# The turn between chunks of a memory recurrence: floors summed in PSUM, near slopes read from PSUM, base products one step sooner

### Which function is being tuned?

```python
def _ln2(M):
    mu = jnp.mean(M, axis=(-2, -1), keepdims=True)
    var = jnp.mean((M - mu) ** 2, axis=(-2, -1), keepdims=True)
    return (M - mu) * jax.lax.rsqrt(var + EPS_LN)

def step(M, kv):
    k_t, v_t = kv
    v_pred = jnp.einsum('bf,bfd->bd', k_t, M)
    surprise = jnp.linalg.norm(v_t - v_pred, axis=-1, keepdims=True)
    delta = k_t[:, :, None] * v_t[:, None, :]
    M = M + eta_c[None, :, None] * surprise[:, :, None] * delta
    return (_ln2(M), None)

M, _ = jax.lax.scan(step, M0, (kT, vT))
...
mem_out = jnp.einsum('btf,bfd->btd', q, M)
```

### What was edited?

- The constants of the 15 later floors are scaled by ScalarE (`floors`), added to the bank by TensorE, and come to `level` with the products in one copy. VectorE no longer makes these floors for chunks after the first.
- Products, floors and variance columns move to bank 5 (`p_q_var`, 48 columns); the first product and floor alone (2 columns) are in bank 2.
- Near slopes: the table's slopes, the variance columns and the spread are summed in bank 7; only row 0 is copied to SBUF, and VectorE's first turning of the slopes reads the others from the bank. Far slopes get their variance columns by matmul too.
- The memory is scaled at steps 4, 5, 7, 8 in place of 5, 7, 8, 9; ScalarE's copies for the next chunk's base products move one step sooner (`vv_next` five), one VectorE product goes to step 12 and the other to the start of step 13 (both were at the end of step 13).

```diff
     NEAR, BY_PE = 8, 6
-    MEM_STEPS = (5, 7, 8, 9)
+    MEM_STEPS = (4, 5, 7, 8)
     RHO_STEP = 2
...
             lin = sb("lin", [P, CH], scope=A)
+            floors = sb("floors", [B, CH], scope=A)
             w_diag = sb("w_diag", [B, BY_PE, B], scope=A)
...
-        p_and_var = banks[7][0:B, 8 * CH:10 * CH].rearrange("p (a j) -> p a j", a=2)
+        p_q_var = banks[5][0:B, 8 * CH:11 * CH].rearrange("p (a j) -> p a j", a=3)
+        first_slopes = banks[5][0:B, 12 * CH:13 * CH]
+        near_slopes = banks[7][0:B, 8 * CH:8 * CH + NEAR * NU].rearrange("p (t u) -> p t u", t=NEAR)
+        p_q_first = banks[2][0:B, 0:2].rearrange("p (a j) -> p a j", a=2)
+
+        def three(ap, rows):
+            n = rows.stop - rows.start
+            return ap[:, rows].unsqueeze(2).to_broadcast([P, n, 3])
...
+            def of_var(out, rows):
+                for b in range(B):
+                    pe.matmul(out, pick[:, B - 1 - b:2 * B - 1 - b], three(prods[:, b, 2, :], rows), start=False, stop=False)
+
             def far_rows(c):
...
                 if c >= 1:
-                    pe.matmul(far.rearrange("p (t u) -> p t u", t=CH - NEAR)[:, :, 0:CH - NEAR - 1], of_sequence[:, :],
-                              spread[:, NEAR:CH, NEAR + 1:CH], start=False, stop=False)
+                    far_3d = far.rearrange("p (t u) -> p t u", t=CH - NEAR)
+                    pe.matmul(far_3d[:, :, 0:CH - NEAR - 1], of_sequence[:, :], spread[:, NEAR:CH, NEAR + 1:CH], start=False, stop=False)
+                    of_var(far_3d[:, :, CH - NEAR - 1:], slice(NEAR, CH))
+                    pe.matmul(far_3d[:, :, CH - NEAR - 1:], of_sequence[:, :], three(turns[:, 2, :], slice(NEAR, CH)), start=False,
+                              stop=False)
                 for u in range(BY_PE):
...
                     pe.wait_ge(slope_parts, parts_of(c) + 1)
-                    pe.matmul(banks[5][0:B, 0:NEAR * CH], of_sequence[:, :], spread[:, 0:NEAR, :].rearrange("p t u -> p (t u)"),
-                              start=True, stop=True).then_inc(slope_out, 1)
+                    pe.wait_ge(slope_ready, 2 * c + 1)
+                    pe.matmul(first_slopes, of_sequence[:, :], spread[:, 0, :], start=True, stop=True).then_inc(slope_out, 1)
+                    pe.matmul(near_slopes[:, 1:NEAR, 0:CH], of_sequence[:, :], spread[:, 1:NEAR, :], start=False,
+                              stop=True).then_inc(slope_out, 1)
                 if c < NCH - 1:
...
                         pe.matmul(banks[0][of(b), 0:CH], vT_all[:, c, b, :], qg[:, b, 0:CH], start=True, stop=False)
+                    pe.wait_ge(vv_kept, 2 * c + 2)
                     pe.wait_ge(squared, c + 1)
                     pe.wait_ge(prods_made, c + 1)
                     for b in range(B):
-                        pe.matmul(banks[2][0:B, 0:2 * CH], pick[:, B - 1 - b:2 * B - 1 - b],
-                                  prods[:, b, 0:2, :].rearrange("p a j -> p (a j)"), start=(b == 0), stop=False)
-                        m = pe.matmul(p_and_var, pick[:, B - 1 - b:2 * B - 1 - b], prods[:, b, 0:3:2, :], start=(b == 0), stop=False)
+                        pe.matmul(p_q_first, pick[:, B - 1 - b:2 * B - 1 - b], prods[:, b, 0:2, 0:1], start=(b == 0), stop=False)
+                    for b in range(B):
+                        m = pe.matmul(p_q_var, pick[:, B - 1 - b:2 * B - 1 - b], prods[:, b, :, :], start=(b == 0), stop=False)
+                    pe.wait_ge(tab_in[1 - half], landed(c + 1))
+                    pe.matmul(near_slopes, ident[0:B, 0:B], slope[:, 1 - half, 0:NEAR, 1:NR:2], start=True, stop=False)
+                    of_var(near_slopes[:, :, CH:NU], slice(0, NEAR))
                     m.then_inc(base_done, 1)
...
                     m.then_inc(kv_prods_done, 1)
+                    pe.wait_ge(floors_made, c + 1)
+                    pe.matmul(p_q_var[:, 1, 1:CH], ident[0:B, 0:B], floors[:, 1:CH], start=False, stop=False)
                     pe.wait_ge(turned, c + 1)
-                    pe.matmul(banks[2][0:B, 0:2 * CH], of_sequence[:, :], turns[:, 0:2, :].rearrange("p a j -> p (a j)"), start=False,
-                              stop=True).then_inc(products_done, 1)
-                    pe.matmul(p_and_var, of_sequence[:, :], turns[:, 0:3:2, :], start=False, stop=True).then_inc(products_done, 1)
+                    pe.matmul(p_q_first, of_sequence[:, :], turns[:, 0:2, 0:1], start=False, stop=True).then_inc(products_done, 1)
+                    pe.matmul(p_q_var, of_sequence[:, :], turns[:, :, :], start=False, stop=True).then_inc(products_done, 1)
+                    pe.matmul(near_slopes[:, :, CH:NU], of_sequence[:, :], three(turns[:, 2, :], slice(0, NEAR)), start=False, stop=False)
             pe.wait_ge(w_rows_made, NCH)
...
-                def clamp(u, p):
-                    q, tau_u = level[:, 2 * u + 1:2 * u + 2], tau[:, u:u + 1]
+                def clamp(u, p, q):
+                    tau_u = tau[:, u:u + 1]
                     dve.wait_ge(tau_made, n0 + u)
...
                     s = slope[:, half, u + 1:end, 2 * u + 3:NR:2]
+                    s_old = s
+                    if u == 0 and c >= 1:
+                        dve.wait_ge(slope_out, 3 * c)
+                        s_old = near_slopes[:, 1:NEAR, 1:NU]
                     j0, nt, nu = Z_TILES[u // GROUP]
                     first = Z_AT[u // GROUP] + (u - j0) * nt * nu
                     z = now[0:B, half, first:first + nt * nu].rearrange("p (t u) -> p t u", t=nt)[:, u + 1 - j0:end - j0, u - j0:nu]
-                    counted(stt(s, z, w[:, 0, u:u + 1], s, ALU.mult, ALU.add))
+                    counted(stt(s, z, w[:, 0, u:u + 1], s_old, ALU.mult, ALU.add))
...
-                p_0, minus_q = level[:, 0:1], level[:, 1:2 * CH:2]
                 if c >= 1:
-                    lin_at = done
-                    p_0, minus_q = banks[2][0:B, 0:1], banks[2][0:B, CH:2 * CH]
                     dve.wait_ge(products_done, 2 * c - 1)
                     dve.wait_ge(rescaled, c)
-                counted(stt(level[:, 1:2], const_now[:, 0, 0:1], level[:, TAU_SQ[1]:TAU_SQ[1] + 1], minus_q[:, 0:1],
-                            ALU.mult, ALU.add))
-                if c >= 1:
+                    lin_at = done
+                    counted(stt(level[:, 1:2], const_now[:, 0, 0:1], level[:, TAU_SQ[1]:TAU_SQ[1] + 1], banks[2][0:B, 1:2],
+                                ALU.mult, ALU.add))
                     dve.wait_ge(scan_chain, lin_at)
                     spread_out(0, NEAR, 0)
-                dve.wait_ge(scan_chain, done)
-                clamp(0, p_0)
-                counted(stt(level[:, 3:2 * CH:2], const_now[:, 1:CH, 0], level[:, VAR:VAR + 1], minus_q[:, 1:CH], ALU.mult,
-                            ALU.add))
-                if c == 0:
+                    dve.wait_ge(scan_chain, done)
+                    clamp(0, banks[2][0:B, 0:1], level[:, 1:2])
+                    dve.wait_ge(slope_ready, 2 * c)
+                    carry_eps(-1)
+                else:
+                    counted(stt(level[:, 1:2], const_now[:, 0, 0:1], level[:, TAU_SQ[1]:TAU_SQ[1] + 1], level[:, 1:2],
+                                ALU.mult, ALU.add))
+                    dve.wait_ge(scan_chain, done)
+                    clamp(0, level[:, 0:1], level[:, 1:2])
+                    counted(stt(level[:, 3:2 * CH:2], const_now[:, 1:CH, 0], level[:, VAR:VAR + 1], level[:, 3:2 * CH:2], ALU.mult,
+                                ALU.add))
                     dve.sem_inc(slope_ready, 1)
-                dve.wait_ge(scan_chain, done)
-                carry_eps(-1)
-                dve.wait_ge(slope_ready, 2 * c + 1)
+                    dve.wait_ge(scan_chain, done)
+                    carry_eps(-1)
                 add_square(0, done)
...
                         far_at = done
+                    if t == CH - 3 and c < NCH - 1:
+                        stt(prods[:, :, 2, :], qg[:, :, CH:2 * CH], -2.0 / (F * D), v_next, ALU.mult, ALU.mult).then_inc(prods_made, 1)
                     add_linear(t)
...
                     carry_eps(t)
-                    clamp(t + 1, level[:, 2 * t + 2:2 * t + 3])
+                    clamp(t + 1, level[:, 2 * t + 2:2 * t + 3], level[:, 2 * t + 3:2 * t + 4])
                     square_at = done
-                    if t == CH - 3 and c < NCH - 1:
+                    if t == CH - 4 and c < NCH - 1:
                         dve.wait_ge(old_kept, c + 1)
                         v_next = vT_all[:, c + 1, :, 0:CH]
                         stt(prods[:, :, 0, :], qg[:, :, 0:CH], 2.0, v_next, ALU.mult, ALU.mult)
-                        stt(prods[:, :, 2, :], qg[:, :, CH:2 * CH], -2.0 / (F * D), v_next, ALU.mult, ALU.mult).then_inc(prods_made, 1)
                     add_square(t + 1, square_at)
...
                 if c >= 1:
+                    const_now = now[0:B, half, Z_W + K_W:TAB_W].rearrange("p (u k) -> p u k", k=3)
+                    act.wait_ge(tab_in[half], landed(c))
```

(30 more changed lines are left out.)

### What does the profiler show before the change?

The page is one execution under the profiler, slowest core; times in us unless marked ns, Lnnn a source line. Parts: engine busy times, 40 slices in busy tenths (PEclk is TensorE's granted clock), DMA queues, the critical chain, the costliest instruction groups (busy, mean ns, idle before and its releaser), DMA issues.

```text
span 1472.8 us, 30013 instructions
## 1 busy us (share of the span) xinstructions
PE 1125.4 (76%) x8846; PEld 735.7 (50%) x8846; DVE 1017.2 (69%) x5160; ACT 830.5 (56%) x2661; POOL 415.7 (28%) x555
## 2 busy tenths in 40 slices
PE   7998998998998997146566665566656666589996
PEld 3665665665666775123333333333333333268995
DVE  3555555555536554689999999999999999854444
ACT  3565565565642442156666666666666666634652
POOL 3775676675743000010000000000000000014304
PEclk9999999999999998555555555555555555589999
DMA  4000000000000111360000000000000000002311
GB/s 181 1 2 1 2 1 1 2 1 1 2 8 1 40 40 40 68 198 9 9 7 9 9 9 10 7 9 9 8 10 7 10 9 8 3 1 64 92 48 51
DMA packets 54994, 36.32 MB, mean 25 GB/s; under 512 B 31392, under 2 KB 50728, under 8 KB 54064
## 3 DMA queue, kind: packets, MB, share of 16 engines
q1 hardware_dynamic: 52336, 30.94, 7.4%
q0 software_dynamic: 1536, 3.15, 0.7%
q10 hardware_dynamic: 960, 0.31, 0.2%
HBM read 18.91 MB, written 13.97 MB: 22 GB/s over the span
## 4 chain that ended last, share of the span: by engine, by line
DVE 41%; PE 12%; issue 4%; ACT 1%; DMA 1%; SPq 1%; DVEq 0%; ACTq 0%; POOLq 0%; POOL 0%
DVE level L1253 13%; DVE partial L1253 8%; DVE slope L1253 6%; DVE step_w L1253 5%; DVE y L1253 5%; PE bank L1041 2%; PE bank L1056 2%; PE bank L1001 2%; PE bank L1012 2%; PE bank L887 1%; PE bank L893 1%; DVE prods L1253 1%; DVE xw L1534 1%; DVE x_rows L1253 0%; DVE tab L1250 0%
## 5 line engine op out<-in xcount | busy, mean ns | idle before, releaser
L503 POOL TENSOR_SCALAR probs<-probs,row_stats 128x512 f32<-128x512 f32 (+3 forms) x256 | 273.5, 1083 | 146.3 <-DVE row_stats L1266 146.2
L1757 ACT ACTIVATE probs<-masked,row_stats 128x512 f32<-128x512 f32 (+3 forms) x256 | 141.5, 554 | 167.9 <-DVE row_stats L1159 167.1
L1874 ACT ACTIVATE w<-level,y 4x2 f32<-4x2 f32 x512 | 151.7, 296 | 140.8 <-DVE y L1253 122.3
L546 POOL TENSOR_SCALAR w_diag<-ident,w 4x4 f32<-4x4 f32 x192 | 57.9, 302 | 608.9 <-ACT w L1874 595.3
L1886 ACT ACTIVATE tau<-w,partial,slope 4x1 f32<-4x1 f32 x480 | 185.1, 386 | 52.3 <-DVE partial L1253 9.8
L859 PE MATMUL bank<-kg_all,mem 64*128 64x32 f32 x248 | 59.2, 400 | 107.0 <-ACT mem L1858 107.0
L1253 DVE SCALAR_TENSOR_TENSOR level<-slope,w,partial 4x36 f32<-4x36 f32 (+15 forms) x512 | 119.8, 234 | 22.0 <-ACT w L1874 1.4
L1253 DVE SCALAR_TENSOR_TENSOR slope<-now,w,slope 4x80 f32<-4x80 f32 (+14 forms) x512 | 131.5, 257 | 0.6 <-issue 0.4
L1253 DVE SCALAR_TENSOR_TENSOR partial<-now,step_w,level 4x36 f32<-4x36 f32 (+15 forms) x512 | 116.8, 228 | 19.3
L1159 DVE CUSTOM_DVE_ANT_0 masked<-bank,mask 128x512 f32<-128x512 f32 (+3 forms) x256 | 114.9, 486 | 8.3 <-PE bank L623 7.3
L623 PE MATMUL bank<-qk_pair 64*128 64x256 f32 (+3 forms) x512 | 107.2, 496 | 13.2 <-DVE row_stats L1159 12.4
(11 more groups left out here) (324 smaller groups left out, 2360.4 us busy)
## 6 DMA issues: line engine op xcount, KB each, us to landing
scratch_gram<-gram SPq DMA_DIRECT2D x3, 768.0 KB, 4.1
weights<-in_W SPq DMA_DIRECT2D x2, 1024.0 KB, 12.4
gg_rows<-scratch_g SPq DMA_DIRECT2D x128, 4.0 KB, 1.6
gg_rows<-scratch_gm SPq DMA_DIRECT2D x128, 4.0 KB, 1.6
vv_rows<-scratch_vt SPq DMA_DIRECT2D x128, 8.0 KB, 1.7
weights<-in_we SPq DMA_DIRECT2D x1, 2048.0 KB, 8.7
spare<-in_we SPq DMA_DIRECT2D x1, 2048.0 KB, 13.3
scratch_y<-vT_all SPq DMA_DIRECT2D x8, 256.0 KB, 2.4
```

Source lines behind the costliest of these rows:

```text
L503: pool.tensor_scalar(probs[:, i % SLOTS, hh, 0:W], probs[:, i % SLOTS, hh, 0:W], row_stats[:, i % 8, hh, 2:3], None, ALU.mult).then_inc(pr ...
L546: pool.tensor_scalar(w_diag[:, u, :], ident[0:B, 0:B], w[:, 0, u:u + 1], None, ALU.mult).then_inc(diag_made, 1)
L1757: act.activation(probs[:, i % SLOTS, hh, 0:W], masked[:, i % 2, hh, 0:W], ACT.Exp, bias=row_stats[:, i % 8, hh, 0:1], scale=-1.0, accum_ou ...
L1874: act.activation(w[:, :, t:t + 1], level[:, 2 * t + 1:2 * t + 2].unsqueeze(1).to_broadcast([B, 2, 1]), ACT.Sqrt, bias=y[:, t:t + 1], scale ...
```

### How fast was the old version?

| what | value |
| --- | --- |
| median of 3 runs | 1476.15 us (1473.19 to 1477.16) |
| profiled execution, its own time / its span | 1474.59 us / 1472.8 us |
| busy over the span | PE 1125.4 us (76%), DVE 1017.2 us (69%), ACT 830.5 us (56%), POOL 415.7 us (28%) |
| chain that ended last, by engine | DVE 41%, PE 12%, issue 4%, ACT 1% |
| granted TensorE clock, mean | 0.743 of full speed |
| slices of the recurrence (about the 18th to the 34th of 40) | DVE 9 tenths or more, ACT 6, PE 5 or 6, clock 5 tenths |

### What did the forecast say?

VectorE's own order and its hand-overs to ScalarE were taken to bound the 31 turns between chunks. The terms summed to 31 x (-0.25 - 0.12 + 0.05) = -9.9 us, giving 1466 us, with a range of 1461 to 1473.

### Did it help?

Change in run time: -1.1%.

The changed kernel takes 1459.16 us (median, 1458.07 to 1461.3) against 1474.67 us for the kernel before; the ratio is 0.9893, 95% interval 0.9876 to 0.9911. By the ratio that is 15.8 us less (0.0107 x 1474.67), between 13.1 and 18.3 us; the two medians lie 15.5 us apart. The forecast was 1466 us, with a range from 1461 to 1473, so the kernel is faster than the range allowed.

What follows compares the result with a forecast made beforehand.

Steps and rivals of the forecast that it cites:

- The floors would give 0.25 us per turn: Start of a chunk: the carry can start where VectorE's 15 floors stood, 0.25 us off VectorE per turn.
- The start of a chunk would give no more than that: First clamp to first partial, at each of 31 turns: the whole term is -0.25 us per turn.
- Both the floors and the copy of the near slopes had to shrink: Start of a chunk: ScalarE's copy and the partial both end at 918.76, so both must shrink for 0.25 us to count.
- The products would give 0.12 us per turn: End of a chunk: two base products cost the chain 0.27 us; one moves into a wait, about -0.12 us per turn.
- Step 4 would lose 0.02 us to the memory copy: ScalarE at step 4: a memory copy beside the copy of the scale, charged 0.02 us per turn.
- The longer base block would cost 0.03 us per turn: TensorE's base block: starts about 0.9 us sooner, may take some 0.8 us longer; charged 0.03 us per turn.
- The rival of a slower kernel: TensorE's longer base block and far-slope matmuls make the state product over 0.5 us late, about 1481 us; slower 0.05.

### Why was the prediction right in direction and too small?

The kernel became 15.8 us faster (ratio 0.9893, 0.9876 to 0.9911), and the forecast was 10 us. The main cause is the start of a chunk: the stretch from the first weight of a chunk to the second fell from 1.719 to 1.386 us, 0.333 us at each of 31 turns, 10.3 us. It fell because VectorE lost two things that stood between the first clamp and the first partial, the making of the 15 floors and a wait, and because ScalarE's copy of row 0 came soon enough for VectorE to use the time.

The forecast was 0.32 us per turn, and 0.486 us were found. Two terms were mis-sized: the start of a chunk by 0.083 us and step 4 by 0.075 us, together 4.9 us over 31 turns. Behind most of both is the same thing, a second wait ahead of one operation, which the prediction put at nothing: 0.069 us each.

- **The floors would give 0.25 us per turn: right in size.** With the floors made by VectorE again in the changed kernel, that stretch grew by 0.258 us and the kernel took 1468.01 us (ratio 0.9950). The Trainium skill, VectorE: DVE Perf Modes, section Rules for kernel authors, advises for chained VectorE operations to cut the count of operations, not the semaphores; the first half agrees with this 0.258 us.

- **The start of a chunk would give no more than that: the first step that failed.** The prediction took the 0.31 us between the carry's start (918.21) and the partial's (918.52) as given. With one wait, the partial starts 0.23 us behind the carry (910.05 to 910.28 in the changed kernel). The other 0.08 us came of a second wait ahead of the partial, for a copy of ScalarE's that was long done; the change dropped it. Put back alone, it added 0.069 us per turn. 0.258 + 0.069 = 0.327 us, against 0.25 us forecast and 0.333 us found. The Trainium skill, VectorE: DVE Perf Modes, section The DRAIN you can't avoid, says that a semaphore after each of eight chained copies costs nothing extra. That is one semaphore per operation, which no run here sets against none; a second wait on one operation, as here, is not what it measured.

- **Both the floors and the copy of the near slopes had to shrink: right.** The prediction read that the copy ends when the partial does (918.76), but not who waits for it. It is not ScalarE's own next work, tau: with an added copy of 112 columns ahead of tau, tau started 0.20 us later and nothing changed (1.388 us, ratio 0.9897). What needs the copy is VectorE's second `level` of the chunk, which reads row 0 of it. With the floors off VectorE and the wait gone, but all 8 rows summed and copied as before, VectorE sat idle for 0.22 us on the copy, the stretch was 1.643 us, and the kernel took 1467.26 us (ratio 0.9945). So the floors and the wait give 0.070 us with the whole copy and about 0.33 us with row 0 alone.

- **The products would give 0.12 us per turn: right, by two errors that cancel.** The prediction read 0.27 us in the chain as the cost of two products, and charged about half for the one that stays there. In truth the two together cost 0.15 us (1.200 against 1.050 us for that step), since the first fits into the gap between step_w and partial, where VectorE waits for its own result. One alone costs 0.03 us there, and the other 0.01 us in its new gap; the step that now has both grew by 0.030 us. Net 0.120 us. The Trainium skill, VectorE: DVE Perf Modes, in The DRAIN you can't avoid with its pointer to Two Vector instructions with no wait between them, lets a next operation that nothing holds start early. This trace agrees, with 0.13 us from y to step_w (909.79 to 909.92) though each lasts 0.20 us.

- **Step 4 would lose 0.02 us to the memory copy: the second step that failed, wrong in sign.** It gained 0.055 us. Before, ScalarE waited for its own copy of the scale, and that wait stood beside the wait for y ahead of the next w, which came 0.29 us after y in place of 0.23 us. The memory copy at step 4 takes the wait earlier. Moving the wait alone to step 5, with no memory copy moved, gave 0.069 us at that step. The copy itself costs the 0.01 us between the two; for it alone the forecast of 0.02 us was near.

- **The longer base block would cost 0.03 us per turn: right.** The turn from the last w to the next first one grew by 0.022 us (2.742 to 2.764 us), and stayed at 2.744 us where the floors were added but not the near slopes and variance columns. Measured against the last w, the block started some 0.8 us sooner, where 0.9 us were forecast, and took some 1.0 us longer (914.48 to 915.52 before, 905.78 to 907.78 after), where 0.8 us were.

In sum: -0.333 - 0.055 - 0.120 + 0.022 = -0.486 us for these steps; the median chunk is shorter by 0.474 us, 14.7 us over 31. The first w to the last is 16.07 us shorter in the two traces; most of the 1.4 us left lies in single steps that last 0.1 to 0.35 us longer, 0.14 us per chunk in the trace before and 0.10 us after. They have a pattern: 15 of the 19 such steps before, and 13 of the 16 after, hold the place where the count of VectorE's instructions, waits that stand alone included, passes another 128, and only 32 to 34 of the 480 steps hold such a place. Why VectorE pauses there, and whether the change has a part in it, no run here tests.

The rival of a slower kernel, an overrun of TensorE's block by over 0.5 us, did not come: TensorE's state product started 0.46 us after the last w of the chunk (907.26 to 907.72) in place of 0.44 us (915.20 to 915.64).

### What carries over to other kernels?

In a chain of small dependent operations, read the start-to-start gap of each pair against the gap of the same pair elsewhere in the trace. What is more than that can be a second wait ahead of the later operation, even one satisfied long ago, and it can be moved to an operation that has none. Cutting an operation from the chain pays only up to the next arrival: list what the following operations read, and shorten that too. Here, with the wait gone, the floors taken off without the short copy left the stretch at 1.643 us, the short copy with the floors still on VectorE left it at 1.644 us, and both brought it to 1.386 us. Work with no place of its own goes into the gap between an operation and the one that reads its result: one per gap is nearly free, a second is not.

### What was not expected of the hardware?

A second wait ahead of one operation can cost time even if what it waits for is done: 0.069 us on VectorE between carry and partial, where ScalarE's copy ended 0.65 us before the carry (917.77, 918.42), and 0.069 us on ScalarE ahead of w, where the copy of the scale ended 0.24 us before y (903.75, 903.99). In both places the wait that got an entry of its own in the queue is the one that ends last, and the one written second in the kernel; w started 0.094 us after the end of y in place of 0.034 us. Where the entry of its own ends first, the second wait costs nothing that shows: at each tau the wait for w stands alone and ends 0.05 to 0.08 us before the partial in most steps, and tau starts 0.035 us after the end of the partial, as quickly as w with its one wait. Whether writing the two waits of the partial in the other order would have been enough, no run here tests.

A product of 128x64 elements (0.205 us each) costs 0.03 us in a gap of 0.24 us between dependent operations of 4 partitions, and 0.01 us in one of 0.27 us; two in the same gap of 0.24 us widen it to 0.40 us.
